# Causal attention with values for two key tiles at once and single maxima; wave attention with the next block's exponentials between the copies of turned weights

**Profile.** How to read it: one execution, slowest core, us unless ns; L and a number is a source line. 1 busy time by engine, 2 the same in 40 slices (tenths; PEclk the granted TensorE clock), 3 DMA queues, 4 the chain that set the end, 5 groups by cost and what they waited for, 6 DMA issues and landing times. The chain is left out here.

```text
span 9562.3 us, 113873 instructions
## 1 busy us (share of the span) xinstructions
PE 7864.0 (82%) x40464; PEld 3426.0 (36%) x40468; DVE 5837.8 (61%) x9578; ACT 4560.5 (48%) x5752; POOL 433.1 (5%) x629
## 2 busy tenths in 40 slices
PE   5556888898788889769795968788887888897999
PEld 3442222344322234346442433322233333342344
DVE  5654888443588844449753545699965555453455
ACT  6773777434377743443233333277742444433232
POOL 0000000000000000001000000000000111100000
PEclk7776999999799999879997989899998676898999
DMA  0001000000100000012100000200001000000000
GB/s 10 1 1 42 16 16 11 18 0 2 42 18 15 11 18 1 2 35 69 42 7 8 2 3 9 42 15 18 11 8 42 14 16 13 15 1 1 0 15 9
DMA packets 168948, 148.30 MB, mean 16 GB/s; under 512 B 97392, under 2 KB 132528, under 8 KB 167152
## 3 DMA queue, kind: packets, MB, share of 16 engines
q1 hardware_dynamic: 168432, 141.48, 5.0%
HBM read 112.30 MB, written 27.53 MB: 15 GB/s over the span
## 5 line engine op out<-in xcount | busy, mean ns | idle before, releaser
L1234 DVE TENSOR_REDUCE a_halves<-a_ring 128x1 f32<-128x512 f32 (+3 forms) x3840 | 2315.7, 657 | 494.2 <-PE a_ring L1075 354.7
L1218 ACT ACTIVATE a_prob<-a_s_ps 128x1024 f32<-128x1024 f32 (+3 forms) x1920 | 1810.5, 980 | 986.8 <-PE a_s_ps L1112 981.2
L1075 PE MATMUL a_ring<-a_ks,a_qs 51*128 51x512 bf16 (+3 forms) x3840 | 1002.1, 397 | 370.2 <-DVE a_halves L1234 235.7
L510 ACT ACTIVATE m_gated<-m_gate_ps,m_ba 128x512 f32<-128x512 f32 x896 | 615.2, 687 | 1331.2 <-PE m_gate_ps L427 1244.7
L457 PE MATMUL m_out_ps<-m_hid,m_wd 128*128 128x512 f32 x2048 | 1052.5, 596 | 3.1 <-DVE m_hid L659 3.1
L1128 PE MATMUL a_o_ps<-a_prob,v 128*9 128x512 f32 (+3 forms) x7680 | 1036.6, 614 | 7.2 <-ACT a_prob L1218 3.5
L1112 PE MATMUL a_s_ps<-a_qs,a_ks 51*128 51x512 bf16 (+3 forms) x3840 | 757.0, 392 | 135.1 <-ACT a_qs L1196 71.4
L659 DVE TENSOR_TENSOR m_hid<-m_gated,m_weight_ps 128x512 f32<-128x512 f32 x512 | 352.0, 688 | 560.8 <-PE m_out_ps L457 361.3
L1112 PEld LDWEIGHTS a_s_ps<-a_qs,a_ks 51*128 51x128 bf16 x3840 | 186.6, 94 | 1088.7 <-ACT a_prob L1218 638.3
L650 DVE SCALAR_TENSOR_TENSOR m_hid<-m_up_ps,m_bb,m_gated 128x512 f32<-128x512 f32 x384 | 288.3, 751 | 465.5 <-PE m_out_ps L457 459.9
L457 PEld LDWEIGHTS m_out_ps<-m_hid,m_wd 128*128 128x128 f32 x2048 | 385.3, 190 | 477.2 <-issue 448.2
(11 more groups left out here) (482 smaller groups left out, 10399.6 us busy)
## 6 DMA issues: line engine op xcount, KB each, us to landing
s_cn<-c_rows SPq DMA_DIRECT2D x64, 512.0 KB, 3.6
heads<-i_part SPq DMA_DIRECT2D x192, 128.0 KB, 1.7
a_qs<-heads SPq DMA_DIRECT2D x768, 32.0 KB
a_ks<-heads SPq DMA_DIRECT2D x768, 32.0 KB
m_wa<-in_L_ffn_W SPq DMA_DIRECT2D x2, 2048.0 KB
m_wd<-in_L_ffn_W SPq DMA_DIRECT2D x2, 2048.0 KB
x<-in_L_attn_a_x SPq DMA_DIRECT2D x1, 2048.0 KB, 7.9
a_qs<-a_zero_bf SPq DMA_DIRECT2D x128, 12.0 KB
```

The lines of the kernel that those rows point to most:

```text
L510: nc.scalar.activation(gated[0:rows, u % 2, :], gate_ps[0:rows, u % 2, :], ACT.Silu if glu else ACT.Relu, bias=bias).then_inc(s.gated, 1)
L1075: mm = nc.tensor.matmul(ring[:, (use + i) % 3, 0:keys], qs[rows, g, pair, q * 128:(q + 1) * 128], ks[rows, g, pair, kh * TB:kh * TB + keys ...
L1218: nc.scalar.activation(prob[:, step % 4, 2 * pair:2 * pair + 2, off:TB], s_ps[:, use % 2, :, off:TB], ACT.Exp, scale=SCALE).then_inc(s.s_r ...
L1234: V.reduce_max(halves[:, q // 4, j * 4 + q % 4, kh:kh + 1], ring[:, use % 3, 0:keys], AX.X).then_inc(s.ring_read, 1)
```

**Old kernel.**

- time, median of 3 runs: 9564.24 us (9559.31 to 9566.58)
- the profiled execution: its time, its span: 9564.04 us, 9562.3 us
- busy share: TensorE, VectorE, ScalarE, GpSimd: 82%, 61%, 48%, 5%
- mean granted clock of TensorE: 0.897
- first and last turn of weights in wave attention: 76.3 us, 711.8 us
- first and last diagonal mask in causal attention: 7413.2 us, 8228.2 us

**Computes.**

```python
sample_pos = centers[None, :, None] + stride_grid[None, None, :] * freq_avg[..., None] + phase_avg[..., None]
valid = (sample_pos >= 0) & (sample_pos < l)
idx = jnp.clip(sample_pos.astype(jnp.int32), 0, l - 1)
values = jnp.take_along_axis(x[:, :, None, :], idx[:, :, :, None], axis=1)
...
scores = qk[..., None] * rel * SCALE
env = jnp.exp(-rel / jnp.clip(decay_avg, 0.1, None)[:, :, None, None])
...
attn = jax.nn.softmax(scores, axis=-1) * env * mask.astype(x.dtype)
attn = attn / (attn.sum(-1, keepdims=True) + 1e-08)
out = jnp.einsum('blhsd,blhs->blhd', values, attn).reshape(b, l, c)
```

```python
dots = jnp.einsum('bhid,bhjd->bhij', q, k) * scale
causal = jnp.triu(jnp.ones((n, n), dtype=bool), k=1)
dots = jnp.where(causal, mask_value, dots)
attn = jax.nn.softmax(dots.astype(jnp.float32), axis=-1).astype(dots.dtype)
out = jnp.einsum('bhij,bhjd->bhid', attn, v)
```

**Change tried.** In causal attention the values of two key tiles are multiplied one after the other at every second tile, and the products for maxima are issued singly. In wave attention the sampling pass goes from ScalarE to VectorE, the exponentials for the next block's weights are issued between the copies of turned weights, the distances two blocks ahead, and the steps for the next group stand at other places.

```diff
+        VALUES = 2 if causal else 1
...
-            if causal:
-                done -= done % 2
...
-            TOGETHER = 2 if causal else 1
+            TOGETHER = 1
...
-                    if pair == 1:
-                        if kt:
-                            values(it, kt - 1)
-                        elif it:
-                            values(it - 1, steps(1 - half) - 1)
+                    if pair == 1 and kt % VALUES == 0:
+                        for back in range(VALUES, 0, -1):
+                            if kt:
+                                values(it, kt - back)
+                            elif it:
+                                values(it - 1, steps(1 - half) - back)
...
-            def sample(i):
...
-            def raise_weights(i):
+            def raise_weights(i, e0, heads):
...
-                act.wait_ge(s.biased, k + 1)
-                if i >= 2:
-                    act.wait_ge(s.turned, use(i - 1, 0))
-                for e in range(H):
+                if e0 == 0:
+                    act.wait_ge(s.biased, k + 1)
+                    if i >= 2:
+                        act.wait_ge(s.turned, use(i - 1, 0))
+                for e in range(e0, e0 + heads):
...
-            sample(0)
             logarithm(0)
             distance(0)
-            raise_weights(0)
-            sample(1)
+            raise_weights(0, 0, H)
+            distance(1)
             for i in range(NB):
-                if i + 1 < NB:
-                    distance(i + 1)
-                    raise_weights(i + 1)
-                if i + 2 < NB:
-                    sample(i + 2)
                 count = len(stretches(i))
+                raised = 0
+                ahead = i // SUBS + 1
+                if i % SUBS == 3 and ahead < GROUPS:
+                    logarithm(ahead)
                 for n in range(count):
                     take_weights(i, n)
                     if n == 1 and i:
                         place_output(i - 1)
+                    if n == 1 and ahead < GROUPS and i % SUBS in (1, 2):
+                        (functions, exponentials)[i % SUBS - 1](ahead)
+                    heads = -(-(H - raised) // (count - n)) if n < 3 else H - raised
+                    if i + 1 < NB and heads:
+                        raise_weights(i + 1, raised, heads)
+                        raised += heads
                 take_output(i)
-                if i // SUBS + 1 < GROUPS:
-                    step = (functions, exponentials, logarithm, None)[i % SUBS]
-                    if step is not None:
-                        step(i // SUBS + 1)
+                if i + 2 < NB:
+                    distance(i + 2)
...
             def round_samples(i):
-                n = width(i)
-                dve.wait_ge(s.sampled, i + 1)
+
+                (k, q), n, (lo, hi) = divmod(i, SUBS), width(i), window(i)
+                if i >= 2:
+                    dve.wait_ge(s.dist_done, i - 1)
                 v = samp[:, i % 2, 0:n]
+                link(V.tensor_scalar(v, cell[:, lo:hi], inv_f[:, k % 2, q:q + 1], start[:, k % 2, q:q + 1], ALU.mult, ALU.add))
                 link(V.tensor_scalar(v, v, ROUND, -ROUND, ALU.add, ALU.add))
...
             round_samples(0)
+            round_samples(1)
             hit(0)
+            weigh(0)
             for i in range(NB):
                 ahead = i // SUBS + 1
-                if i + 1 < NB:
-                    round_samples(i + 1)
                 if i % SUBS == 3 and ahead < GROUPS:
                     set_bias(ahead)
-                weigh(i)
                 if i + 1 < NB:
                     hit(i + 1)
+                if i + 2 < NB:
+                    round_samples(i + 2)
+                if i + 1 < NB:
+                    weigh(i + 1)
                 if i % SUBS < 3 and ahead < GROUPS:
                     (add_biases, score, sum_up)[i % SUBS](ahead)
```

More of the change, by code:

```diff
@@ L1181, in _ @@
                         turn(it + 1)
-            values(STEPS - 1, steps(1) - 1)
+            for back in range(VALUES, 0, -1):
+                values(STEPS - 1, steps(1) - back)
             end = GROUPS * NM + 3 * (STEPS - 1)
@@ L2371, in wave_attention @@
         s = semaphores(nc, name, "loads consts permuted setup products wave_in query_in query_silu wave_done waved env_in env_done "
-                                 "exp_in exp_done sum_in log_done biased chain sampled rounded dist_done share_done hit "
+                                 "exp_in exp_done sum_in log_done biased chain rounded dist_done share_done hit "
                                  "raised weighted turned moved cleared out_done o_copied permuted_o placed")
@@ L2539, in take_values @@
                 copy.then_inc(s.moved, 1)
-            def sample(i):
-                k, q = divmod(i, SUBS)
-                lo, hi = window(i)
-                act.wait_ge(s.env_in, k + 1)
-                if i >= 2:
-                    act.wait_ge(s.hit, i - 1)
-                activate(samp[:, i % 2, 0:hi - lo], cell[:, lo:hi], ACT.Identity, bias=start[:, k % 2, q:q + 1],
-                         scale=inv_f[:, k % 2, q:q + 1]).then_inc(s.sampled, 1)
             def distance(i):
```

**Effect.** New time over old: 0.9758, so faster.

The changed kernel takes 9333.90 us (median; 9328.20 to 9335.59) against 9564.92 us before, a ratio of 0.9758 with a 95% interval of 0.9742 to 0.9775: 231 us faster.

What follows compares the result with a forecast made beforehand. TensorE, half at its lower clock, was taken to bound causal attention and ScalarE to pace wave attention; 9564 less 110 and 60 us gave 9394 us, range 9260 to 9510.

Steps and rivals of the forecast that it cites:

- Causal attention, forecast 110 us: Causal attention, some 820 us: 65 us of idle time back plus some 45 us from a higher clock, 110 us.
- The two mechanisms: Causal attention: TensorE idles less, as single maxima wait for one bank, 65 us; busier TensorE gets a higher clock, 45 us.
- The mis-sized term: Causal attention: TensorE's granted clock rises from 0.72 to about 0.78, some 45 us; at 1.00, gain well over 200 us.
- The strongest way to the other side: Causal mask products split overlapping heads, costing 100 us, and new waits eat the wave gain: about 9600 us; slower 0.08.
- Wave attention, forecast 60 us: Wave attention, some 640 us, paced by ScalarE: 75 us of waits filled, 29 us sampling moved, 45 us new waits.
- All three terms: Wave attention: exponentials fill waits for turned weights, about 75 us; sampling leaves ScalarE, 29 us; new waits cost 45 us.
- waits for turned weights: Wave attention: the next block's exponentials fill most of ScalarE's waits for turned weights, saving about 75 us.
- the sampling pass: Wave attention: the 0.95 us pass leaves ScalarE for VectorE in 32 blocks, saving 29 us.
- new waits for the next group: Wave attention: next group's exponentials stand early, behind a VectorE scoring burst; 45 us charged, about 6 in each of 7 groups.

**Why the prediction was right on direction, and low on size.**

Forecast were 9394 us in a range of 9260 to 9510; measured were 9334 us, 60 us less and within the range. The main cause of the 231 us is causal attention: with the causal part of the change alone the kernel took 9413.6 us against 9560.8 before, 147 us less, and its stage went from 815 to 669 us. Wave attention with the interleaved list is the second: with that part alone the kernel took 9476.2 us against 9559.1, 83 us less.

- **Causal attention, forecast 110 us, measured 146 in the trace.** The two mechanisms were the right ones: TensorE idles less because it no longer waits for two banks at once, and what it does runs at a higher clock. Half of 131 us of idle time was expected back, 65 us; 82 came back (131 to 49 us), 66 of them as the products' wait for freed banks, which fell from 100 to 34 us. The forecast had read that wait off the weight loads, 122 us of 600, more than the 98 us that TensorE idled there; the products themselves waited 77 us for it, so the reading that most of the idle time is this wait holds all the same. The clock was expected to go from 0.72 to 0.78, worth 45 us (on 685 us of busy time these figures give 53); it reached 0.90, and busy time fell by 64 us, from 684 to 620. The mis-sized term is the clock, and the sum had no term for the extra work of single issue. By busy time times clock (an estimate) the stage held 499 us of work at the full clock before and 558 after: the 499 us at 0.90 would take 555, so the clock was worth some 129 us, and the extra work cost some 65. The forecast treated the clock as a small consequence of shorter waits and of a longer unbroken stretch. Undoing one half at a time showed a source of its own: with maxima still paired, two value tiles in a row lifted it from 0.75 to 0.81 at nearly the same idle time (134 and 127 us), and took 45 us off the busy time. That the length of the stretch is what lifts it is argued; what was tested is the order of the products.
- **Both halves carry the gain.** With values single the kernel took 9420.2 us, with maxima paired 9414.9, with neither 9476.2, with both 9333.9. From neither, single maxima save 56 us and double values 61, together 142 (by the ratios 0.56%, 0.73% and 1.59% of the time before). That they are worth more together than the 117 us of the two alone is not shown: the difference is 0.30%, and each ratio is known to 0.17%. Single maxima cut the idle time, from 134 to 60 us, but make more work; double values, added to them, took the busy time from 686 to 620 us at a clock of 0.90 instead of 0.82.
- **The strongest way to the other side was real, but smaller than the gain.** It said that the kernel would slow down because single issue puts a mask product between the products of two heads that overlap, at 0.2 us for each of 512 pairs, 100 us in all. There are 256 such pairs (8 query tiles, 2 pairs, 16 groups); the price was 0.41 us for one with 512 columns at the full clock (0.94 against 0.53). Over the stage this is about 60 us of TensorE time at the full clock, estimated from busy time times clock in four runs. The shorter waits and the clock paid for it.
- **Wave attention, forecast 60 us, measured 67 in the trace.** All three terms held: waits for turned weights fell by 77 us (75 forecast), ScalarE's busy time by 30 (29 forecast for the sampling pass), and new waits for the next group came to 46 us (45 forecast), 34 of them the wait for its scores that the forecast had named. That each term came out within 2 us is partly luck: with the same wave attention the last turn of weights started anywhere from 634.6 to 645.2 us. With the sampling pass put back on ScalarE the stage ended 18 to 28 us later, at 662.8 us; so the interleaving without it was worth 49 us (711.8 to 662.8).
- **Not forecast: 19 us in stages with unchanged code.** Between the first attention and the causal stage the trace is 6477 us before and 6458 after, and 6452 to 6471 in six variants, one of which, with wave attention as before, had 6470. It was not settled what sets this.

The Trainium skill, page "TensorE: Matmul & The Clock Gate", section "A second HAM failure mode: psum-queue depth-cycling", tells of a kernel whose TensorE idles briefly again and again as it cycles through accumulation banks, so that its clock goes up and down. This trace agrees: with three banks in a ring and waits of paired products of up to 1.7 us the granted clock of the kernel before moved between the two levels of 1.2 and 2.4 GHz. It was 0.50 from 7700 to 7713 us and 1.00 from 7714 to 7716. In the two microseconds from 7715 TensorE waited for freed banks, busy 0.39 us of the first and 0.28 of the second, and from 7717 to 7720 the clock was 0.50 again. The mean over the causal stage was 0.73.

**What to carry to other kernels.**

Where TensorE is the busiest engine and its granted clock is below 1.00, read its idle time and its busy time apart: an edit may save on either. Ask for every group of products issued together which resources it waits for at once; single issue shortens the wait, but where two products run side by side it can cost more TensorE time. When a list is interleaved, check what the moved steps wait for, since new waits can give much of the gain back: here 46 us of 107.

**What the runs showed of the hardware.**

The granted clock does not follow from the idle share alone. With paired maxima TensorE idled 16.8% of the causal stage at a clock of 0.75, and with the same products in another order, two value tiles in a row, 17.0% at 0.81; with paired maxima and a useless product added to most units it idled 16.4%, also at 0.81. Two profiles of the same causal code gave 0.73 and 0.75.

Two products whose operands lie in different halves of the partitions cost about as much as one: a pair of 512 columns lasted 0.38 us, and two single ones 0.38 and 0.39 us, at a granted clock of 1.00. The Trainium skill, page "TensorEngine Tiling (Array Packing)", section "Key Properties", says that different tiles of the array can load weights and multiply in parallel; the trace agrees in these rows, and where a mask product over all 128 partitions stood between them, the two took 0.94 us instead of 0.53 with their masks.
